# Probabilities times values of a head pair: one product over both query tiles instead of two, and the next pair's QK product moved

**Profiler page.** How to read it: one execution, slowest core, us unless ns; L and a number is a source line. 1 busy time by engine, 2 the same in 40 slices (tenths; PEclk the granted TensorE clock), 3 DMA queues, 4 the chain that set the end, 5 groups by cost and what they waited for, 6 DMA issues and landing times. The chain is left out here.

```text
span 3780.0 us, 80895 instructions
## 1 busy us (share of the span) xinstructions
PE 3627.7 (96%) x32332; PEld 3364.3 (89%) x32332; DVE 3248.0 (86%) x5418; ACT 2829.1 (75%) x4467; POOL 982.6 (26%) x1100
## 2 busy tenths in 40 slices
PE   5889999999999999999999999999999999999977
PEld 4779999999999999999999999999999999999954
DVE  6889889898898899988898899899898998995447
ACT  4667878778787878788787778788788878786521
POOL 1332222222222322322222223223222322220000
PEclk7789999999999999999999999999999999999979
DMA  7888878878787878878787778878787878772000
GB/s 185 167 164 170 152 146 164 154 150 165 151 160 151 160 147 162 154 152 162 150 163 155 151 154 154 156 154 159 155 159 157 154 159 152 138 147 41 10 28 17
DMA packets 236326, 541.67 MB, mean 143 GB/s; under 512 B 27952, under 2 KB 89904, under 8 KB 235952
## 3 DMA queue, kind: packets, MB, share of 16 engines
q0 software_dynamic: 151776, 432.06, 63.5%
q1 hardware_dynamic: 84176, 104.44, 9.2%
HBM read 99.15 MB, written 5.24 MB: 28 GB/s over the span
## 5 line engine op out<-in xcount | busy, mean ns | idle before, releaser
L430 POOL DMA_DIRECT2D sums<-relu x1024 | 906.8, 934 | 2366.8 <-DVE relu L956 1551.9
L839 ACT ACTIVATE probT<-banks 128x512 f32<-128x512 f32 (+1 forms) x2048 | 940.3, 516 | 632.6 <-PE banks L471 632.2
L636 PE MATMUL banks<-ctxT,qk_sb 128*128 128x400 f32 (+1 forms) x6144 | 1250.7, 352 | 4.7 <-DVE nmA L1150 3.8
L636 PEld LDWEIGHTS banks<-ctxT,qk_sb 128*128 128x128 f32 x6144 | 1091.2, 189 | 8.1 <-DVE nmA L1150 5.1
L471 PE MATMUL banks<-ident,prob 128*128 128x128 f32 (+1 forms) x6848 | 958.7, 279 | 21.3 <-ACT product L813 6.4
L951 DVE SCALAR_TENSOR_TENSOR sums<-relu,slope,sums 128x1601 f32<-128x1601 f32 x497 | 932.8, 1877 | 0.0
L1150 DVE CUSTOM_DVE_ANT_0 prob<-banks,sums 128x1200 f32<-128x1200 f32 x512 | 719.4, 1405 | 219.7 <-PE banks L636 132.6
L828 ACT ACTIVATE prob<-prob,nm 128x1601 f32<-128x1601 f32 x512 | 840.2, 1641 | 78.7 <-DVE nm L1150 76.1
L471 PEld LDWEIGHTS banks<-ident,prob 128*128 128x128 f32 (+1 forms) x6848 | 787.9, 142 | 120.7 <-issue 46.5
L785 ACT ACTIVATE relu<-dist,neg_knot 128x1601 f32<-128x1601 f32 x512 | 841.1, 1644 | 44.3 <-DVE sums L951 34.0
L671 PE MATMUL banks<-probT,value 128*64 128x128 f32 (+1 forms) x13312 | 784.0, 275 | 17.2 <-DVE xcur L1107 17.0
(11 more groups left out here) (149 smaller groups left out, 1946.2 us busy)
## 6 DMA issues: line engine op xcount, KB each, us to landing
sums<-relu POOLq DMA_DIRECT2D x512, 400.5 KB, 5.7
sums<-relu POOLq DMA_DIRECT2D x512, 400.0 KB, 4.2
dist<-in_fside SPq DMA_DIRECT2D x16, 1601.0 KB, 9.1
wpair<-products SPq DMA_DIRECT2D x128, 128.0 KB, 2.7
maskb<-in_mask SPq DMA_DIRECT2D x16, 800.5 KB, 5.9
ctxT_in<-in_ctxT SPq DMA_DIRECT2D x16, 800.5 KB, 5.9
wpair<-in_wv SPq DMA_DIRECT2D x128, 64.0 KB, 3.4
wo<-in_wo SPq DMA_DIRECT2D x256, 32.0 KB, 3.0
```

The costliest lines, as they stand in the source:

```text
L430: nc.gpsimd.dma_start(sums[:, parity, BY_DMA, lo:hi], buf[:, lo:hi], accum_op=ALU.add).then_inc(added[i], 16)
L636: last = mat(psum[:, 3 * c + i, 0:z - a], qk_sb[:, parity, qp, k % 2, (k // 2) * P:(k // 2 + 1) * P].bitcast(F32R), ctxT[:, s % 2, cp, a:z ...
L839: last = fun(probT[0:m, (u - 1) % 2, ts[0]:ts[-1] + 1, :], psum[0:m, 4 + g % 2, 0:len(ts) * P].rearrange("p (t q) -> p t q", q=P), ACT.Copy)
```

**Old kernel.**

| what | value |
|---|---|
| time, median of 3 runs | 3779.23 us (3776.03 to 3780.75) |
| the profiled execution: time, span | 3781.75 us, 3780.0 us |
| busy share of the span: PE, PEld, DVE, ACT, POOL | 96%, 89%, 86%, 75%, 26% |
| 1500 to 2000 us: PE, DVE, ACT busy | 493.38, 450.14, 401.00 us |
| L671 (product with the values), matmul records | 13312, starting from 271.1 to 3627.3 us |
| L849 (copy of four value tiles) | 384, 603 ns each |
| L785 and L828 (ACT, 128x1601) | 512 each, 1644 and 1641 ns |
| granted TensorE clock between 1000 and 3000 us | 1.00 |

**Reference program.**

```python
q = jnp.einsum('bfd,dnh->bfnh', x, Wq) * H ** (-0.5)
k = jnp.einsum('btd,dnh->btnh', src, Wk)
v = jnp.einsum('btd,dnh->btnh', src, Wv)
hbias = jax.nn.relu(dist[..., None] @ Wth + bth)          # 32 terms
qs_bias = (hbias @ Wto + bto)[..., 0]
logits = jnp.einsum('btnh,bfnh->bnft', k, q) + bias + qs_bias[:, None]
w = jax.nn.softmax(logits, axis=-1)
out = jnp.einsum('bnft,btnh->bfnh', w, v)
return jnp.einsum('bfnh,nhd->bfd', out, Wo)
```

**Modification.** PVa and PVb of a pair become one task PV, in unit 1 of the next pair, with 256 query columns instead of 128 in each matmul; the transposed probabilities get a place for each query tile, and both tiles are copied out of bank 6 at once. Unit 3 holds no product any more. QK of the next pair goes from unit 1 to the end of unit 0, behind the last transposes. ScalarE copies V2 in unit 0, ahead of that unit's exponential, instead of at the start of unit 1.

```diff
@@ -61,20 +61,19 @@
     if p == 6 and s < STEPS - 1:
         slots[2].append(("XN1", s + 1))
     if G >= 1:
-        slots[1].append(("PVb", G - 1))
+        slots[1].append(("PV", G - 1))
         slots[2].append(("O", G - 1))
-    slots[3].append(("PVa", G))
     return slots
 
 
 def bank7_slots(G):
     if G == GROUPS - 1:
         return [[("V2", G)], [], [], []]
-    return [[("V2", G)], [("QK", G + 1)], [("V0", G + 1)], [("V1", G + 1)]]
-
-
-
-DRAIN6 = [("PVb", GROUPS - 1), ("O", GROUPS - 1)] + [(name, STEPS - 1) for name in ("XN2", "H0", "H1", "Y")]
+    return [[("V2", G), ("QK", G + 1)], [], [("V0", G + 1)], [("V1", G + 1)]]
+
+
+
+DRAIN6 = [("PV", GROUPS - 1), ("O", GROUPS - 1)] + [(name, STEPS - 1) for name in ("XN2", "H0", "H1", "Y")]
 ALL6 = [("XN1", 0)] + [t for G in range(GROUPS) for slot in bank6_slots(G) for t in slot] + DRAIN6
 ALL7 = [("V0", 0), ("V1", 0), ("QK", 0)] + [t for G in range(GROUPS) for slot in bank7_slots(G) for t in slot]
 SIX = {task: i for i, task in enumerate(ALL6)}
@@ -145,7 +144,7 @@
         ctxT = sb("ctxT", [P, 2, 2, TE])
         ctxT_in = sb("ctxT_in", [P, T])
         prob = sb("prob", [P, 2, T])
-        probT = sb("probT", [P, 2, TT, P])
+        probT = sb("probT", [P, 2, TT, FT, P])
         value = sb("value", [P, 2, TT, P])
 
         wpair = sb("wpair", [P, 2, 3, P])
@@ -216,7 +215,7 @@
         wqkvT, cmask, sa_xT = flatH[:, 0:3 * D], flatH[:, 3 * D:6 * D], flatH[:, 6 * D:8 * D]
         woT = outT[:, 0, :]
         hmask = sb("hmask", [P, SH])
-        flatT = probT[:, :, :, :].rearrange("p a b c -> p (a b c)")
+        flatT = probT[:, :, :, :, :].rearrange("p a b f c -> p (a b f c)")
         flatV = value[:, :, :, :].rearrange("p i a b -> p (i a b)")
         qkr = flatT[:, 0:512].rearrange("p (a b) -> p a b", a=2)
         rot1 = flatT[:, 512:1024].rearrange("p (a b) -> p a b", a=2)
@@ -668,8 +667,8 @@
                         pe.wait_ge(turn_copied, done + 6)
                     m = rows_of(t)
                     for h in range(2):
-                        last = mat(psum[h * HD:(h + 1) * HD, 6, 0:P], value[0:m, at % 2, t, h * HD:(h + 1) * HD],
-                                   probT[0:m, h, t, :], start=(t == 0), stop=(t == TT - 1))
+                        last = mat(psum[h * HD:(h + 1) * HD, 6, 0:S], value[0:m, at % 2, t, h * HD:(h + 1) * HD],
+                                   probT[0:m, h, t].rearrange("p f c -> p (f c)"), start=(t == 0), stop=(t == TT - 1))
                 last.then_inc(six, 1)
 
             def pair(s, p, G):
@@ -688,7 +687,7 @@
                         pe.wait_ge(seven_copied, SEVEN["QK", G] + 1)
                     unit_scores(s, u, k, p % 2)
                     turns = G > 0 or k > 0
-                    by_halves = mains and mains[0][0][0:2] == "PV"
+                    by_halves = mains and mains[0][0] == "PV"
                     if by_halves:
                         both_pv(mains[0], groups_turned(s, u - 1))
                     if turns:
@@ -703,9 +702,13 @@
                     if G == 0 and k == 0:
                         pe.wait_ge(sa_added, B + 1)
                     for task in tasks7:
-                        bank7(task)
+                        if task[0] != "QK":
+                            bank7(task)
                     if turns:
                         unit_turn(s, u, (2, 3), p, k)
+                    for task in tasks7:
+                        if task[0] == "QK":
+                            bank7(task)
 
             sa_project(FIRST_BATCH)
             sa_turn(FIRST_BATCH)
@@ -715,7 +718,7 @@
             every_pair(pair)
             unit_turn(STEPS, 0, range(4), 0, 1)
             for task in DRAIN6:
-                if task[0] == "PVb":
+                if task[0] == "PV":
                     both_pv(task, groups_turned(STEPS, 0))
                 else:
                     bank6(task)
@@ -836,7 +839,7 @@
                     act.wait_ge(turned, groups_turned(s, u) + (g + 1))
                     ts = tiles_of(g)
                     m = rows_of(ts[-1])
-                    last = fun(probT[0:m, (u - 1) % 2, ts[0]:ts[-1] + 1, :],
+                    last = fun(probT[0:m, (u - 1) % 2, ts[0]:ts[-1] + 1, (u - 1) // 2 % 2, :],
                                psum[0:m, 4 + g % 2, 0:len(ts) * P].rearrange("p (t q) -> p t q", q=P), ACT.Copy)
                     if g == 3 and k == 0:
                         last = last_value_copy(p)
@@ -862,8 +865,6 @@
                     u = 4 * p + k
                     if k == 0 and G > 0:
                         value_copy("V1", G)
-                    elif k == 1:
-                        value_copy("V2", G)
                     elif k == 3 and G < GROUPS - 1:
                         value_copy("V0", G + 1)
                     turns = G > 0 or k > 0
@@ -874,6 +875,8 @@
                     else:
                         act.wait_ge(turned, 1)
                         last_value_copy(p).then_inc(turn_copied, 1)
+                    if k == 0:
+                        value_copy("V2", G)
                     if p == PAIRS - 1 and k == 2 and s < STEPS - 1:
                         split_high(s + 1, (s + 1) % 2)
                     unit_exp(s, u, k, p % 2)
@@ -1096,8 +1099,8 @@
                 dve.wait_ge(six, SIX[task] + 1)
                 if name in ("XN1", "XN2"):
                     last = v.tensor_copy(xnT[:, int(name == "XN2")], ps[:, 0:S])
-                elif name in ("PVa", "PVb"):
-                    last = v.tensor_copy(outT[:, int(name == "PVb"), :], ps[:, 0:P])
+                elif name == "PV":
+                    last = v.tensor_copy(outT[:, :, :].rearrange("p f c -> p (f c)"), ps[:, 0:S])
                 elif name == "O":
 
                     dve.wait_ge(rinv_done, of + 1)
```

**Outcome.** The edit cost 4.8% of the run time.

The changed kernel takes 3959.47 us (3957.96 to 3960.95, 4 runs), the kernel before beside it 3777.63 us: ratio 1.0482, 95% interval 1.0469 to 1.0495, or 181.8 us more.

What follows compares the result with a forecast made beforehand. TensorE was taken to bound the kernel, 493 of 500 us busy. Per step 6 x 0.9 less 0.6 made about 4.8 us lost, over 15 steps 72 us, giving 3850 us, range 3742 to 3915.

Steps and rivals of the forecast that it cites:

- TensorE's own gain: Merged product on TensorE: 5.5 to 5.9 us instead of 6.0 to 6.1, say 0.3 us gained a pair.
- ScalarE has one catch-up left: ScalarE, idling 2 to 2.7 us behind each product twice a pair, keeps only one such catch-up after the change.
- 17.7 us from the product's end to QK: ScalarE's work before QK may start takes 17.7 us, TensorE arrives after 16.5: about 1.2 us wait in an ordinary pair.
- a possible addition: VectorE, held in unit 1 until the long product ends, may add some waits where it has extra work; no size given.
- QK's move: At QK's new place TensorE waits about 1.2 us for ScalarE in an ordinary pair; no separate cost given.
- the forecast 0.9: Loss in each of six pairs a step, 0.9 us, with about 1.2 us of wait set against 0.3 gained.
- The pairs with the feed-forward: In these two pairs a step TensorE would hardly wait; 0.6 us a step is subtracted from the loss.

**Why the prediction was wrong in size and right in direction.**

The kernel became slower by 181.8 us (4.8%); forecast were 3850 us and a loss of 72. Two things cost that time, and the losses of the two runs that take them apart add up to 185 us. The product in one place leaves three units in a row in which TensorE runs ahead of VectorE and ScalarE: with QK put back and the product left merged the kernel took 3880 us, 102 over the kernel before. QK moved out of unit 1 leaves that unit's transposes nothing between their halves: the move alone in the kernel before took 3861 us, 83 more.

- **TensorE's own gain was small: 0.3 us a pair. Right in size.** The product takes 5.76 us instead of twice 3.00, 0.24 less. In the last step, where no bias terms are made and the other engines have time, the merged product with QK in its old place brings a pair from 25.33 to 24.98 us. Nearly all of it comes from making it in one place: two pieces right behind each other give 25.05.
- **ScalarE has one catch-up left, and TensorE waits for it. Right as a mechanism.** The idle time of ScalarE behind the product went from waits of up to 2.7 us, twice a pair, to one of 5.6. Half of ScalarE's bias term left out saves the changed kernel 75 us and the kernel before 27. The merged order with QK back, and with half of the two bias terms taken from ScalarE and VectorE, fell from 3880 to 3759 us, with TensorE's instructions unchanged.
- **17.7 us from the product's end to QK, against 16.5 of TensorE, so 1.2 us of wait and 0.9 lost in an ordinary pair. This step failed: the wait was under-sized.** The 16.5 holds for the kernel before (25.68 less 6.0, 0.86 and 2.36), but the chain took 18.24 us (2179.73 to 2197.97), so the wait was near 1.7, and an ordinary pair lost 1.57 us (25.68 to 27.25). The forecast counted ScalarE's work as if it never paused; but in unit 3 the exponential waits 0.63 us for VectorE, which in turn started unit 2 only when TensorE's scores came. The chain runs through both engines. The prediction had named VectorE only as a possible addition, without a price.
- **QK's move was taken as the place where the wait falls, with no cost of its own. That failed too.** In the kernel before, with the product left in two pieces, the move alone makes an ordinary pair 0.72 us longer: 0.51 us because the two halves of unit 1's transposes share two banks and QK no longer fills the time of the copy, and 0.2 us because QK follows V2 in the same bank in the same unit. The last step, where ScalarE has time, loses as much. With the product merged the 0.72 us come about otherwise: with QK in unit 1 the second part of unit 0's transposes starts 17.62 us behind the product's end, with QK moved 17.27; but QK, which had run within that time, then stands behind it. Merging alone, with QK in its old place, costs an ordinary pair 0.85 us (25.68 to 26.53). That this lies near the forecast 0.9 is luck: the forecast was for the kernel with QK moved.
- **The pairs with the feed-forward would hardly wait, and gain 0.3 each. Wrong, and the largest part of the miss.** From product to product they went from 27.08 to 28.13 and from 27.47 to 29.04 us. Their extra matmuls stand ahead of scores, so they hold up VectorE and ScalarE as well: in the second of them ScalarE idled 1.04 us for the transposes of unit 2 instead of catching up. With QK in its old place the two still lost 0.32 and 1.46 us. The pair that splits the context, taken as an ordinary one, went from 25.70 to 29.00, and the next, which had been late in the kernel before, from 27.6 to 27.4; no run takes that loss apart.

A step (8 pairs) so lost 12.0 us (210.8 to 222.8) and not 4.8; over 15 steps that is 180 us. Of the 7.2 us that the forecast lacked, 3.2 lie in the two pairs with the feed-forward, 2.7 in the four ordinary ones, and 1.3 in the pair with the split and the next.

The Trainium skill, PSUM — Partial Sum Buffer, section "Engine vs sequencer instructions", says that the queues of ScalarE and VectorE are strictly first in, first out, and that matmuls run in program order. For TensorE the trace agrees: in unit 1 it came to the second half of the transposes at 2181.08, 0.4 us later than the first half needs (1.35 us against 0.93), though the scores of unit 2 behind them had had their banks free since 2175.90, when VectorE's eviction of unit 1 ended.

**What to carry to other kernels.**

When one engine is full and the others nearly so, the work that only it does is also the time in which the others catch up: spread it among the units that load them, and count each unit by itself before merging two such blocks. A task between two uses of the same buffers hides the copy that frees them; before moving it, ask what will stand there instead. And a chain between two points is to be followed through every engine that it passes, with what each waits for, since a sum of one engine's busy times is only its lower bound.

**What the runs showed of the hardware.**

Making the column-split product (two halves of 64 columns side by side) costs something at its borders: two pieces of 52 records take 6.00 us in two places and 5.83 behind each other, and a pair of the last step falls by 0.28 us (25.33 to 25.05) when they come together, while doubling the width of each matmul brings another 0.07 alone. The Trainium skill, TensorEngine Tiling (Array Packing), section "Key Properties", says that changing the tiling mode drains TensorE; the 0.28 us agree in kind with that, but no run here separates a drain from other costs of the border.
